# Expert inputs built from one 80-column transpose and DMA-sent weight rows; first weights in two pieces; casts shared

### What is the reference?

```python
# x (8,128,512); W, base_w (512,512); A (64,512); router_w (16,512); B (16,512,64)
y = x @ W.T + b + 2.0 * (x @ lora_A[slot]) @ lora_B[slot]      # slot per batch row, R = 16
base = y @ base_w.T + base_b
hid = y @ A.T                                                  # 64 wide
probs = softmax(y @ router_w.T)                                # 16 experts
topw, topi = top_k(probs, 2); topw /= sum(topw) + 1e-6
combine = sum(one_hot(topi) * topw)                            # (.., 16), two entries non-zero
delta = einsum('bse,bsr,eor->bso', combine, hid, B)
return x + base + 0.5 * delta
```

### What does the change do?

g is no longer turned. The 80 columns (hidden 64, weights 16) of a tile are written to `routed` and turned by one transpose. ScalarE copies the 16 weight rows and the 64 hidden rows to SBUF. A DMA writes the weight rows to DRAM, two more read them back with each row repeated over 64 partitions, and one copies the hidden rows to the other 64 partitions. VectorE multiplies the two into g, already turned, three tiles ahead; x runs four tiles ahead. The bias becomes two more rows of `c_stack` and of the transposed LoRA hidden (ones), so GpSimd's add of it is gone; `c_stack` isn't cleared. Tile 0's LoRA product reads the folded rows directly, in eight matmuls. The first weights come in two transfers, not four. VectorE casts the second weights of every k, ScalarE the first. GpSimd makes the low part of half the expert matrices. Part of the loads is issued by ScalarE, and the loops are unrolled.

```diff
-WARM_UP = 13
+WARM_UP = 17
...
+            sp.dma_start(w_raw[:, 0, D:], w_cat[0, :, D:]).then_inc(in_w2_first, 16)
+            sp.dma_start(w_raw[:, 0, 0:D], w_cat[0, :, 0:D]).then_inc(in_w[0], 16)
+            for k in range(1, KC):
+                load_w(k)
...
+            def spread_routing(t):
+                b = t % NB                                     # NB = 3
+                sp.wait_ge(wc_done, t + 1)
+                sp.dma_start(spill[t].rearrange("a j n -> (a j) n"), weight_cols[:, b, :]).then_inc(spilled[b], 16)
+                sp.wait_ge(rt_done, t + 1)
+                sp.dma_start(hidden[RH:P, b, :], hidden[0:RH, b, :]).then_inc(doubled[b], 16)
+                sp.wait_ge(spilled[b], 16 * (t // NB + 1))
+                if t >= NB:
+                    sp.wait_ge(g_done, 2 * (t - NB) + 2)
+                for a in range(2):
+                    sp.dma_start(weight_rows[a * RH:(a + 1) * RH, b, :, :],
+                                 spill[t, a].partition_broadcast(RH)).then_inc(spread[b], 16)
...
-            pool.memset(c_stack[:, :, :].rearrange("p t n -> p (t n)").bitcast(F32), 0.0).then_inc(stack_zeroed, 1)
...
+            pool.wait_ge(ph_done, 1)
+            lora_a_parts(0)
+            lora_a_parts(1)
+            x_lo_part(2)
+            lora_a_parts(2)
+            split_experts_lo(2)
+            x_lo_part(3)
+            lora_a_parts(3)
+            split_experts_lo(3)
+            for t in range(4, NT):
+                x_lo_part(t)
+                lora_a_parts(t)
...
+            def routing_rows(t):
+                b = t % NB
+                act.wait_ge(pe_rt, t + 1)
...
+                nc.scalar.activation(weight_cols[:, b, :], ps_rt[RH:SMALL, :], ACT.Copy).then_inc(wc_done, 1)
+                nc.scalar.activation(hidden[0:RH, b, :], ps_rt[0:RH, :], ACT.Copy).then_inc(rt_done, 1)
...
             for k in range(1, KC):
+                dve.wait_ge(in_w[k], 16)
+                nc.vector.tensor_copy(w_hi[:, k, D:], w_raw[:, k, D:]).then_inc(wh_first, 1)
+                dve.wait_ge(wh_first, k + 2)
+                nc.vector.tensor_tensor(w_lo[:, k, D:], w_raw[:, k, D:], w_hi[:, k, D:].bitcast(F32),
+                                        ALU.subtract).then_inc(wl_first, 1)
...
+            def weigh(t, half):
...
+                nc.vector.tensor_tensor(g[:, js, :], weight_rows[:, b, js, :],
+                                        hidden[:, b, :].unsqueeze(1).to_broadcast([P, GH, P]),
+                                        ALU.mult).then_inc(g_done, 1)
...
-            def g_transpose(t):
...
-                        last = nc.tensor.transpose(ps_gt[half][:, j * P:(j + 1) * P],
-                                                   g[:, c * P:(c + 1) * P], ident[:, :])
...
+            def routing_transpose(t):
+                pe.wait_ge(weights_done, t + 1)
...
+                nc.tensor.transpose(ps_rt, routed[:, t % 2, :], ident[:, :]).then_inc(pe_rt, 1)
...
+            x_first(0)
+            x_other(0)
+            lora_first_transpose()
+            bias()
+            x_first(1)
+            lora_first_product()
+            x_other(1)
+            lora_transpose(1)
+            x_first(2)
+            routing_transpose(0)
+            lora_product(1)
+            x_other(2)
+            lora_transpose(2)
+            x_first(3)
+            lora_product(2)
+            routing_transpose(1)
+            x_other(3)
+            lora_transpose(3)
+            x_first(4)
+            lora_product(3)
+            routing_transpose(2)
...
+            for t in range(NT - 1):
+                iteration(t)        # x_other(t+4), expert 0, lora_transpose(t+4), experts 1-3,
+                                    # routing_transpose(t+3), experts 4-5, lora_product(t+4), expert 6, x_first(t+5), expert 7
```

More of the change, by code:

```diff
@@ L37 @@
 MVN = R + W2N
+MVA = MVN + R
 W2H = W2N // 2
@@ L42 @@
 GC = GN // P
+GH = GC // 2
 SLOTS = 32
@@ L47 @@
 TOPW_EPS = 1e-6
-HR = 3 * R
-FOLDS = (2, 1, 0, 3)
+HR = 4 * R
+HT = HR + 2
+NB = 3
+FOLDS = (1, 0, 2, 3)
 W_LEFT, W_RIGHT = slice(0, D // 2), slice(D // 2, D)
 W2_LEFT, W2_RIGHT = slice(D, D + W2H), slice(D + W2H, D + W2N)
-WARM_UP = 13
+WARM_UP = 17
+ACT_TABLES = 2
 def adaln_ffn_kernel(nc, x_t, x_n, w_cat, tables, slots, b1, b2, experts, out):
@@ L150, in adaln_ffn_kernel @@
         in_exp = [sem(f"in_exp{q}") for q in range(4)]
-        in_xn = [sem("in_xn_first"), sem("in_xn_rest")]
-        stacked = [sem("stacked_even"), sem("stacked_odd")]
+        in_xn = [sem("in_xn_first"), sem("in_xn_next"), sem("in_xn_rest")]
+        stacked = [sem(f"stacked{t}") for t in range(NT)]
+        stacked_bias = sem("stacked_bias")
+        spilled = [sem(f"spilled{n}") for n in range(NB)]
+        doubled = [sem(f"doubled{n}") for n in range(NB)]
+        spread = [sem(f"spread{n}") for n in range(NB)]
         stored = sem("stored")
@@ L236, in _ @@
                 sp.dma_start(lora_raw[:, t, :], src).then_inc(in_lora, 16)
[L237 to L261, removed]
-                sp.wait_ge(out_done, t + 1)
-                dst = out[bass.ds(t, 1), :, :].rearrange("o p n -> p (o n)")
-                src = xn[:, bass.ds(t, 1), :].rearrange("p o n -> p (o n)")
-                sp.dma_start(dst, src).then_inc(stored, 16)
+            def stack_rows(t):
+                for part, done, row in ((c_hi, ch_done, 0), (c_lo, cl_done, 2 * R)):
+                    sp.wait_ge(done, 1)
+                    sp.dma_start(c_stack[row:row + 2 * R, t, :].bitcast(F32),
+                                 part[R * t:R * t + R, :].unsqueeze(1).to_broadcast([R, 2, W2N]).bitcast(F32)
+                                 ).then_inc(stacked[t], 16)
@@ new lines, in _ @@
+            for t in range(1, 5):
+                stack_rows(t)
+            sp.wait_ge(bias_rows, 1)
+            sp.dma_start(c_stack[HR:HT, 2:NT, :].bitcast(F32),
+                         c_stack[HR:HT, 1:2, :].to_broadcast([2, NT - 2, W2N]).bitcast(F32)
+                         ).then_inc(stacked_bias, 16)
+            for t in range(5, NT):
+                stack_rows(t)
+            def spread_routing(t):
[10 more added lines that the diff above has]
+                                 spill[t, a].partition_broadcast(RH)).then_inc(spread[b], 16)
@@ L266, in _, with store @@
+            def store(t):
+                sp.wait_ge(out_done, t + 1)
+                sp.dma_start(out[t], xn[:, t, :]).then_inc(stored, 16)
+            for t in range(NB):
+                spread_routing(t)
+            for t in range(NT - 1):
+                if t >= 1:
+                    store(t - 1)
+                if t + NB < NT:
+                    spread_routing(t + NB)
+            store(NT - 2)
             for half in range(2):
@@ L293, in lora_a_parts @@
             def lora_a_parts(t):
-                la = lora_raw[:, bass.ds(t, 1), 0:KC * R].rearrange("p o (k r) -> p (o k) r", k=KC)
+                cols = a_cols[t % 2]
+                la = lora_raw[:, t, 0:KC * R].rearrange("p (k r) -> p k r", k=KC)
                 pool.wait_ge(in_lora, 16 * NT)
[L297 to L300, removed]
+                if t >= 2:
+                    pool.wait_ge(pe_first, t - 1)
@@ L338, in _ @@
             nc.scalar.activation(w_hi[:, 0, W_RIGHT], w_raw[:, 0, W_RIGHT], ACT.Copy).then_inc(wh_done, 1)
+            act.wait_ge(in_slots, 16)
+            for t in range(NT - ACT_TABLES, NT):
+                slot = act.value_load(slot_row[0:1, t:t + 1], min_val=0, max_val=SLOTS - 1)
+                src = tables[bass.ds(slot, 1), :, :].rearrange("o p n -> p (o n)")
+                act.dma_start(lora_raw[:, t, :], src).then_inc(in_lora, 16)
             for k in range(1, KC):
                 act.wait_ge(in_w[k], 16)
-                nc.scalar.activation(w_hi[:, k, :], w_raw[:, k, :], ACT.Copy).then_inc(wh_done, 1)
@@ L343, in x_hi_part @@
-            def x_hi_part(t, par):
-                xt = xt_raw[:, bass.ds(t, 1), :].rearrange("p o n -> p (o n)")
-                if not (isinstance(t, int) and t < 2):
+                nc.scalar.activation(w_hi[:, k, 0:D], w_raw[:, k, 0:D], ACT.Copy).then_inc(wh_done, 1)
+            def x_hi_part(t):
+                par = t % 2
+                if t >= 2:
                     act.wait_ge(pe_x, t - 1)
-                nc.scalar.activation(x_hi[:, par].rearrange("p k n -> p (k n)"), xt,
+                nc.scalar.activation(x_hi[:, par].rearrange("p k n -> p (k n)"), xt_raw[:, t, :],
@@ L367, in _ @@
                                  ACT.Copy).then_inc(lbh_done, 1)
-            folded_hi(1)
+            load_experts(0)
+            load_experts(1)
+            act.dma_start(xn[:, 0:2, :], x_n[:, 0:2, :]).then_inc(in_xn[0], 16)
+            load_experts(2)
+            for n in range(KC):
+                folded_hi(n)
+            load_experts(3)
+            act.dma_start(xt_raw[:, 4:NT, :], x_t[:, 4:NT, :]).then_inc(in_xt[2], 16)
+            act.dma_start(xn[:, 2:4, :], x_n[:, 2:4, :]).then_inc(in_xn[1], 16)
```

(283 more changed lines are left out.)

367 lines of the change are left out of this document (168 added, 199 removed).

### What did one profiled run look like?

One profiled execution on the slowest core, in us unless ns is written; L12 is line 12 of the kernel. 1 busy time (PEld: TensorE's weight loads), 2 busy tenths in 40 slices (PEclk: granted clock), 3 DMA queues, 4 the chain that ended last, 5 costly groups with the idle time before them and its releaser, 6 DMA issues.

```text
span 110.8 us, 1980 instructions
## 1 busy us (share of the span) xinstructions
PE 103.2 (93%) x633; PEld 93.2 (84%) x633; DVE 69.3 (63%) x161; ACT 34.3 (31%) x74; POOL 34.2 (31%) x43
## 2 busy tenths in 40 slices
PE   5589999899999969999999999999999999999990
PEld 5489999898988838988998899889889988888980
DVE  0875999998599986931890486069319804865210
ACT  4325808996305213303121321134031003121000
POOL 7900237506970640091028006501960000000000
PEclk9999999999999999999999999999999999999999
DMA  3999426995999112230002000200200020001211
GB/s 87 242 293 384 144 53 179 393 421 183 313 358 364 38 44 56 59 108 3 0 0 95 0 0 0 95 6 0 95 0 0 0 95 0 6 24 71 95 47 47
DMA packets 5675, 12.18 MB, mean 110 GB/s; under 512 B 1059, under 2 KB 2851, under 8 KB 5412
## 3 DMA queue, kind: packets, MB, share of 16 engines
q1 hardware_dynamic: 5668, 12.09, 32.5%
HBM read 9.08 MB, written 2.10 MB: 101 GB/s over the span
## 4 chain that ended last, share of the span: by engine, by line
PE 61%; DVE 5%; issue 1%; DVEq 0%
PE pair L619 53%; PE pair L746 6%; DVE w_raw_all L560 1%; DVE chosen L540 1%; PE pair L733 1%; PE pair L731 1%; DVE w_lo_all L570 1%; DVE xn L532 1%; PE pair L723 0%; DVE xn L612 0%; DVE small L526 0%; DVE rest L545 0%; DVE picked L550 0%; DVE neg_max L529 0%; DVE h_stack L512 0%
## 5 line engine op out<-in xcount | busy, mean ns | idle before, releaser
L619 PE MATMUL pair<-e_hi,w_hi_all 128*128 128x512 f32 (+1 forms) x72 | 27.6, 383 | 0.0
L619 PE MATMUL pair<-e_hi,w_lo_all 128*128 128x512 f32 (+1 forms) x72 | 26.6, 369 | 0.0
L619 PE MATMUL pair<-e_lo,w_hi_all 128*128 128x512 f32 (+1 forms) x72 | 26.5, 368 | 0.0
L570 DVE TENSOR_TENSOR w_lo_all<-pair,w_hi_all 128x512 fp32r<-128x512 f32 x16 | 10.4, 686 | 23.1 <-ACT w_hi_all L413 23.1
L289 POOL TENSOR_TENSOR x_lo<-xt_raw,x_hi 128x512 fp32r<-128x512 f32 x8 | 12.8, 1598 | 38.5 <-ACT x_hi L347 38.5
L619 PE MATMUL pair<-p_hi,x_hi 128*128 128x304 f32 x64 | 19.6, 306 | 0.2
L619 PE MATMUL pair<-p_lo,x_hi 128*128 128x304 f32 x64 | 19.3, 301 | 0.0
L619 PE MATMUL pair<-p_hi,x_lo 128*128 128x304 f32 x64 | 19.3, 301 | 0.0
L619 PEld LDWEIGHTS pair<-e_hi,w_lo_all 128*128 128x128 f32 x72 | 13.5, 188 | 2.4
L413 ACT ACTIVATE w_hi_all<-pair 128x512 fp32r<-128x512 f32 x16 | 8.8, 596 | 21.3 <-PE pair L746 21.3
L619 PEld LDWEIGHTS pair<-e_hi,w_hi_all 128*128 128x128 f32 x72 | 13.6, 188 | 1.7
(11 more groups left out here) (77 smaller groups left out, 138.4 us busy)
## 6 DMA issues: line engine op xcount, KB each, us to landing
exp_raw<-experts SPq DMA_DIRECT2D x4, 512.0 KB, 5.7
out<-xn SPq DMA_DIRECT2D x7, 256.0 KB, 2.0
w_raw_all<-w_cat SPq DMA_DIRECT2D x3, 552.0 KB, 5.8
xn<-x_n SPq DMA_DIRECT2D x1, 1536.0 KB, 8.8
xt_raw<-x_t SPq DMA_DIRECT2D x2, 512.0 KB, 7.8
xt_raw<-x_t SPq DMA_DIRECT2D x1, 1024.0 KB, 6.0
c_stack<-c_hi SPq DMA_DIRECT2D x16, 37.0 KB, 2.4
lora_raw<-tables SPq DMA_DIRECT2D x8, 64.0 KB, 2.9
```

Of the source, the lines that this page charges most:

```text
L570: nc.vector.tensor_tensor(gt_lo[:, par, js, :].rearrange("p j n -> p (j n)"), ps_gt[half], gt_hi[:, par, js, :].rearrange("p j n -> p (j n ...
L619: return nc.tensor.matmul(out_ap, lhs, rhs, start=first, stop=last)
```

### How fast was the old version?

| | |
|---|---|
| time, median of 3 runs | 112.92 us (112.71 to 113.36) |
| the profiled execution: time, span | 112.64 us, 110.8 us |
| TensorE matmul busy | 103.2 us (93%), 633 instructions |
| VectorE, ScalarE, GpSimd busy | 69.3, 34.3, 34.2 us |
| granted TensorE clock, mean | 0.999 of full |
| DMA | 12.18 MB, 110 GB/s mean |
| 52 to 62 us: TensorE, VectorE, ScalarE, GpSimd busy | 10.00, 5.41, 2.42, 3.05 us |
| 2 to 10 us: TensorE, DMA share | 6.33 us of 8, 0.93 |

### What did the forecast say?

TensorE was taken to bound the kernel. Less matmul work and two shorter waits made 7.1 us, against 1 us of standing while the deeper pipeline fills: 112.9 - 7.1 + 1.0 = 106.8 us, range 104.2 to 109.5 us.

### Faster or slower?

The edit saved 5.5% of the run time.

| | before | changed |
|---|---|---|
| time, median of 4 runs | 113.14 us (112.71 to 113.73) | 107.98 us (106.93 to 109.30) |
| ratio, 95% interval | | 0.945 (0.938 to 0.953) |
| the profiled execution: time, span | 112.64, 110.8 us | 106.93, 105.1 us |
| TensorE busy | 103.2 us | 99.1 us |
| last expert result added (start, VectorE) | 107.86 us | 102.51 us |

The changed kernel is 5.2 us faster by the medians. Its runs fall into two groups, 106.93 and 107.07 us, and 108.89 and 109.30 us; the ratio is of the lower group. What parts them is taken up with the fourth experiment.

The account below looks back on a forecast made before the run.

Parts of the forecast that it names:

- its main term: Every tile on TensorE: eight transposes of g removed, 7.0 us over eight tiles; eight single transposes cost 0.9 us back.
- a forecast stand of 1.0 us: Pipeline filling, before the first expert matmul: TensorE waits 1 us at x of tile 4, for GpSimd's low parts.
- Tile 0's six more LoRA matmuls: Tile 0's LoRA product: it grows from two matmuls to eight, at 0.16 us each, adding 1.0 us.
- the DMA round trip of the weight rows, two transfers in series at about 2.0 us each, ... should stay hidden: Before the first expert matmul: two tiles of x cover the round trip; steady tiles leave it about 9 us.
- The first wait, sized at 1.0 us: Kernel start: of TensorE's 1.7 us wait for VectorE's first cast, 1.0 us goes, with clearing and some first transfers gone.

Follow-up runs that it names:

- the fourth experiment: The changed kernel with no edit, measured again on another chip: 109.75 us (109.08 to 110.36), ratio to before on the same chip 0.968.

### Why was the prediction right on the time, and where its steps missed?

The prediction was 106.8 us, from 104.2 to 109.5 us, faster with a chance of 0.92. The median of 107.98 us lies inside, and its two quicker runs, 106.9 and 107.1 us, lie close to the point; measured a second time the changed kernel took 109.75 us, 0.25 us outside the range. The sum was right in its main term, three other terms missed, and one loss was left out. That the quicker runs came so near the point is in part luck. The stand that the sum put at nothing cost 2.05 us. Against it a forecast stand of 1.0 us did not come, and two gains that were not in the sum, 0.45 us of slow first transposes and 0.35 us behind the last addition, covered most of the rest.

- **The main cause: the eight transposes of each tile.** The kernel is faster mainly because TensorE, which bounds it, no longer does them. Predicted: 7.0 us of matmul time off the path, 0.9 us back for single ones. In the changed kernel the 0.87 us piece of each tile in the chain of waits is a 0.11 us piece, and a steady tile takes 9.45 instead of 10.15 us. With seven idle transposes per tile put back alone the kernel took 111.05 us, and each steady tile was 10.21 us; five tiles paid, as TensorE's stand of 2.05 us hid the first three. With that stand removed as well, the same transposes moved the end by 5.7 us, in eight tiles. The 6.1 us they are worth are more than the whole net gain of 5.2 us. Tile 0's six more LoRA matmuls cost the 1.0 us forecast.
- **The step that failed: "the DMA round trip of the weight rows, two transfers in series at about 2.0 us each, ... should stay hidden".** It set the first expert matmul, which stood 2.05 us. The rows were ready at 33.5 us, but the sync engine was still issuing transfers of stack rows at about 0.6 us each or more, fourteen of them and one for the bias rows, until 35.1 us. Then the write took 2.84 us to land and the spreading 4.28 us, not 2.0 us each. With the weight rows of tiles 0 and 1 put ahead of the last stack rows, the kernel took 104.47 us and the stand was gone. So two things were missed, and by an estimate from the rows it took both: with 2.0 us for each transfer the first expert matmul would have had its data at about 42.0 us even from the late issue, 1.1 us before TensorE was free for it at 43.07 us. The 2.0 us were read from a store with an idle queue before it; the queue's own work was left out. The Trainium skill, "DMA: Bandwidth & Descriptors", section "Rules for kernel authors", says that spreading transfers over several issuing engines doesn't help their bandwidth and only saves issue time. The issue time is what these rows show to matter: 4.3 us for the last six stack transfers, 30.76 to 35.09 us. No run here spread them over engines.
- **The stand foreseen for x of tile 4 (1 us, for GpSimd) did not come.** TensorE shows no wait for GpSimd there; the low part of 512 columns took GpSimd 1.4 us on average, not 1.6 us, and 1024 expert columns 2.4 us, not 3.2 us.
- **The first wait, sized at 1.0 us, was worth less by itself.** TensorE waited for VectorE's first cast, which GpSimd's clearing of the stack slowed: with the clearing alone put back the cast took 2.34 us instead of 0.32 us. But the first fold matmuls, started 1.06 us earlier, took 2.05 us for eight instead of 1.35 us, so only 0.36 us was left at the second group. With the clearing put back x of tile 0 started at 22.52 us, and in five executions without it between 21.96 and 22.60 us. The whole times leave it open: with the clearing put back, the two runs whose mean granted clock was 1.000 took 108.13 and 108.54 us, over 1 us more than the changed kernel's two quicker runs, without a trace to say where. The start gained 0.9 us in all (x of tile 0 began 1.48 us earlier, 0.54 us of it the bias product's), in part because the LoRA weights' low part, too, was ready in time: TensorE's wait of 0.37 us for it at 19.75 us is gone.
- **A loss that was not foreseen: the clock.** Where TensorE's stand before the first expert matmul was 2.7 us instead of 2.05 us, the granted clock fell to 0.50 behind it and nine matmuls took 3.62 instead of 2.11 us; together with the longer stand that was 2.5 us, in an execution of 109.46 us against one of 106.93 us. In that second measurement of the changed kernel, 109.75 us, all four runs had a mean granted clock of 0.983 or 0.984. That the length of the stand decides fits every trace, but it was not varied by itself. The Trainium skill, "TensorE: Matmul & The Clock Gate", section "What's actually happening", has an idle TensorE fall to 1.2 GHz; the rows agree with the two levels, 0.50 and 1.00.

### What carries over to other kernels?

Matmul work taken out of a stage in which the chain of waits never leaves TensorE is paid back one for one, but work taken out ahead of a stand isn't; so look first for the stand the new order makes. When a change moves data by DMA, add up the issue time of everything in front of it in the same queue, and put what the next stage waits for ahead of what is needed tiles later. A stand on TensorE can cost more than its length, as the clock may fall behind it: here the same kernel took 106.9 us with a stand of 2.05 us, and 109.5 us with one of 2.7 us and a granted clock of 0.50 behind it.

### What did the runs show of the hardware?

- TensorE at the start of a kernel ran slowly under a granted clock shown as 1.00: eight matmuls of 296 columns took 2.05 us from 4.99 us on, directly behind the warm-up matmuls, and 1.35 us from 6.05 us on, behind a wait of 0.88 us. How long this lasts differed from one execution to the next: from 4.98 or 4.99 us on, the same eight took 2.05, 1.92, 1.74, 1.53 and 1.33 us (the last behind a wait of 0.24 us) in five executions whose edits all come later. What decides it was not tried.
- A GpSimd memset of 4.04 us held a VectorE cast that began beside it: 2.34 us instead of 0.32 us, ending at 5.99 us, 0.17 us after the memset. The Trainium skill, "SBUF — State Buffer", section "Who interferes with whom", describes a port pair that one of the two holds for a whole instruction. The rows agree.
- One 8 KB write to DRAM took between 2.84 and 4.52 us to land in two executions of one kernel.
